# Two transformer layers on eight cores: gate and up of feed forward groups 1 to 3 by Strassen's seven products

**Profile.** The page is one execution under the profiler, slowest core; times in us unless marked ns, Lnnn a source line. Parts: engine busy times, 40 slices in busy tenths (PEclk is TensorE's granted clock), DMA queues, the critical chain, the costliest instruction groups (busy, mean ns, idle before and its releaser), DMA issues.

```text
span 2704.8 us, 35430 instructions; the slowest of 8 cores (2693.7 to 2704.8 us)
## 1 busy us (share of the span) xinstructions
PE 2627.1 (97%) x12803; PEld 1210.3 (45%) x13056; DVE 1084.4 (40%) x1681; ACT 506.6 (19%) x964; POOL 71.0 (3%) x125
## 2 busy tenths in 40 slices
PE   6999999989999999999999999999999999999999
PEld 3444444434444444444444444444544444444444
DVE  4332234567873323135523223454244432322323
ACT  4301101234442010102210110120111121011010
POOL 0000000000000000000000000000000000000000
PEclk9999999999999999999999999999999999999999
DMA  8341414333346321321734141411011372212122
GB/s 197 47 70 32 78 24 71 55 63 64 64 71 82 52 48 23 55 39 27 102 53 71 32 73 29 78 24 24 17 32 32 55 125 47 39 32 47 24 61 88
DMA packets 203863, 151.87 MB, mean 56 GB/s; under 512 B 171184, under 2 KB 171312, under 8 KB 203696
## 3 DMA queue, kind: packets, MB, share of 16 engines
q0 software_dynamic: 30064, 90.19, 20.5%
q1 hardware_dynamic: 173632, 59.40, 11.2%
HBM read 189.41 MB, written 8.39 MB: 73 GB/s over the span
## 4 chain that ended last, share of the span: by engine, by line
PE 91%; DVE 3%; DMA 3%; issue 2%; SPq 1%; DVEq 0%; ACT 0%; ACTq 0%; POOLq 0%
PE P L301 24%; PE P L270 24%; PE P L261 24%; PE P L347 5%; PE P L533 4%; PE P L521 4%; PE P L462 2%; PE P L498 2%; PE P L358 1%; DMA U<-U 1%; PE P L477 1%; DMA R<-x 1%; DVE SM L717 1%; DVE U L823 0%; DVE U L804 0%
## 5 line engine op out<-in xcount | busy, mean ns | idle before, releaser
L261 PE MATMUL P<-XT,U 128*128 128x512 bf16 x3007 | 722.2, 380 | 11.0 <-DMA U<-gu_h 2.9
L270 PE MATMUL P<-XT,U 128*128 128x512 bf16 x3012 | 721.4, 379 | 3.2
L301 PE MATMUL P<-U 128*128 128x512 bf16 x3011 | 664.1, 379 | 3.2
L741 DVE TENSOR_TENSOR U<-U,P 128x512 bf16<-128x512 bf16 x384 | 264.1, 688 | 963.1 <-PE P L270 929.6
L588 ACT ACTIVATE U<-P 128x512 bf16<-128x512 f32 x384 | 229.1, 597 | 1607.6 <-PE P L261 1604.5
L261 PEld LDWEIGHTS P<-XT,U 128*128 128x128 bf16 x3072 | 300.2, 98 | 369.0 <-issue 11.7
L270 PEld LDWEIGHTS P<-XT,U 128*128 128x128 bf16 x3072 | 300.9, 98 | 363.7 <-issue 2.7
L301 PEld LDWEIGHTS P<-U 128*128 128x128 bf16 x3072 | 300.5, 98 | 362.5
L762 DVE SCALAR_TENSOR_TENSOR R<-P,R 128x1024 f32<-128x1024 f32 x256 | 312.7, 1222 | 313.7 <-PE P L301 313.4
L347 PE MATMUL P<-U,XT 128*128 128x512 bf16 x751 | 176.4, 384 | 14.1 <-DVE U L804 10.7
L717 DVE BATCH_NORM_STATS2 SM<-R 128x6 f32<-128x512 f32 x192 | 123.1, 683 | 18.1 <-DMA R<-x 10.8
(11 more groups left out here) (72 smaller groups left out, 924.0 us busy)
## 6 DMA issues: line engine op xcount, KB each, us to landing
U<-gu_h POOLq DMA_DIRECT2D x96, 512.0 KB, 5.8
U<-dn_h POOLq DMA_DIRECT2D x16, 1536.0 KB, 13.7
R<-x SPq DMA_DIRECT2D x16, 512.0 KB, 19.0
y<-R SPq DMA_DIRECT2D x16, 512.0 KB, 2.6
U<-wv_h POOLq DMA_DIRECT2D x2, 2048.0 KB, 26.0
U<-wq_h POOLq DMA_DIRECT2D x1, 2048.0 KB, 27.5
U<-wk_h POOLq DMA_DIRECT2D x1, 2048.0 KB, 26.2
U<-wo_h POOLq DMA_DIRECT2D x1, 2048.0 KB, 17.3
```

What stands on the lines that cost most here:

```text
L261: m = e.matmul(ffn_pair(f, use)[:, 0:512], u(c + dc * 128, 128), XT[:, dc * T + b * 512:dc * T + b * 512 + 512], start=dc == 0, stop=dc == 7)
L270: m = e.matmul(ffn_pair(f, use)[:, 512:1024], u(c + dc * 128, 128), XT[:, dc * T + b * 512:dc * T + b * 512 + 512], start=dc == 0, stop=dc ...
L301: m = e.matmul(pr[:, half * 512:half * 512 + 512], u(hid(f, g, h, b) + (i % 4) * 128, 128), u(WD[f] + h * 1024 + half * 512, 512), start=h ...
L741: e.tensor_tensor(u(hid(f, *w), 512), u(TMP + (un % 3) * 512, 512), ffn_pair(f, use)[:, 512:1024], op=ALU.mult).then_inc(S["v_h"], 1)
```

**Timings so far.**

| what | before |
|---|---|
| median time of 3 runs | 2705.68 us (2704.23 to 2705.93) |
| profiled execution: its time / span of its slowest core | 2706.36 us / 2704.8 us |
| TensorE matmul busy | 2627.1 us (97%), 12803 records |
| VectorE busy | 1084.4 us (40%) |
| ScalarE busy | 506.6 us (19%) |
| GpSimd busy | 71.0 us (3%) |
| chain of waits, share of TensorE | 91% |
| granted TensorE clock, core 6 | 0.995 |

**Task.**

```python
def ffn(x, w_gate, w_up, w_down):          # weights int32, times 1/127; hidden size 3072
    h = silu(x @ wg.T) * (x @ wu.T)
    return h @ wd.T

x = x + 0.5 * ffn0(ln(x));  x = x + linear_attention(ln(x));  x = x + 0.5 * ffn0(ln(x))
x = x + 0.5 * ffn1(ln(x));  x = x + softmax_attention(ln(x)); x = x + 0.5 * ffn1(ln(x))
```

**Modification.** Groups 1 to 3 of each feed forward no longer work in units. A quad (group g, pair of chunks p, token half q) covers 256 hidden features by 1024 tokens, with the 1024 input features in two halves. It takes seven products (`m1` to `m7`, Strassen) of quarter blocks, four matmuls each, for gate and for up (`s` = 0, 1), where four units took eight such products. Sums and differences of the weights are made by GpSimd for each pair (`pool_sums`), those of `XT` by VectorE once in each feed forward (`dve_sum_x` in group 0, `dve_diff_x` in place at its end). Products that serve two results go through f32 buffers in SBUF (`SS`), with ScalarE copies and VectorE additions (`act_quad`, `dve_quad`). Group 3 now does all its quads and then its 16 down tiles; the statistics stay beside them on VectorE, and the normalising at the end of feed forwards 0, 1 and 2 moves to ScalarE (`act_apply`). Buffers move in SBUF, and the loads of later weights are reordered and split.

```diff
-        for g in (1, 2):
-            for h in range(6):
-                for b in range(4):
-                    yield g, h, b
+        for g in (1, 2, 3):
+            for p in range(3):
+                for q in range(2):
+                    yield g, p, q, "q"
             for i in range(NTL):
                 yield g, i
-        for b in range(4):
-            for h in range(6):
-                yield 3, h, b
-                if h == 0 and b:
-                    for i in range(4 * b - 4, 4 * b if b < 3 else 10):
-                        yield 3, i
-        for i in range(10, NTL):
-            yield 3, i
...
+    def pe_quad(e, f, use, w):
+        g, p, q = w[:3]
+        k, n = quad(f, g, p, q), 3 * (g - 1) + p
+        c0, c1, sums = chunk(f, 2 * p), chunk(f, 2 * p + 1), AS[f][n % 2]
+        b0, b1, bx = q * 1024, q * 1024 + 512, BX[f][q]
+        pr = (ffn_pair(f, use), ffn_pair(f, use + 1))
+        def product(out, w0, mov, start, stop):
+            for dc in range(4):
+                m = e.matmul(out, u(w0 + dc * 128, 128), mov(dc), start=start and dc == 0,
+                             stop=stop and dc == 3, skip_group_check=True)
+            return m
+        def raw(d0, b):
+            return lambda dc: XT[:, (d0 + dc) * T + b:(d0 + dc) * T + b + 512]
+        def summed(t):
+            return lambda dc: u(bx + t * 2048 + dc * 512, 512)
+        def m2(s):
+            return product(pr[s][:, 512:1024], sums[1] + s * 512, raw(0, b0), True, True)
+        def m5(s):
+            return product(pr[s][:, 0:512], sums[2] + s * 512, raw(4, b1), True, True)
+        def m1(s):
+            return product((P6, P7)[s][:, 0:512], sums[0] + s * 512, summed(0), True, True)
+        def m4(s):
+            return product(pr[s][:, 512:1024], c1 + s * 1024 + 512, raw(4, b0), False, True)
+        def m3(s):
+            return product(pr[s][:, 0:512], c0 + s * 1024, raw(0, b1), False, True)
+        def m7(s):
+            return product(pr[s][:, 512:1024], c0 + s * 1024 + 512, summed(2), False, True)
+        def m6(s):
+            return product(pr[s][:, 0:512], c1 + s * 1024, summed(1), False, True)
+        e.wait_ge(S["o_as"], 5 * (9 * f + n + 1))
+        e.wait_ge(S["v_bs"], 10 * (f + 1))
+        for s in range(2):
+            ffn_freed(e, f, use + s)
+            m2(s).then_inc(S["p_m2"], 1)
+            m5(s).then_inc(S["p_m5"], 1)
+            if k:
+                e.wait_ge(S["v_w2"], 2 * k - 1 + s)
+            m1(s).then_inc(S["p_m1"], 1)
+        for s in range(2):
+            e.wait_ge(S["a_s2"], 2 * k + s + 1)
+            m4(s)
+            e.wait_ge(S["v_s25"], 2 * k + s + 1)
+            m3(s).then_inc(S["p_c"], 1)
+        for s in range(2):
+            e.wait_ge(S[("a_sc", "v_hc")[s]], k + 1)
+            m7(s)
+            m6(s).then_inc(S["p_ms"], 1)
...
+    def act_apply(e, n):
+        p, i, q = n // 16, n % 16, n % 8
+        k = 16 * (1, 3, 4).index(p) + i
+        f = (0, 1, 2)[(1, 3, 4).index(p)]
+        e.activation(sm(C_NM + q), sm(C_MV + 2 * q), AF.Copy, scale=-1.0).then_inc(S["a_nm"], 1)
+        e.wait_ge(S["a_nm"], k + 1)
+        e.wait_ge(S["a_rs"], n + 1)
+        e.activation(sm(C_NB + q), sm(C_NM + q), AF.Copy,
+                     scale=sm(C_RS + q)).then_inc(S["a_nb"], 1)
+        e.wait_ge(S["a_nb"], k + 1)
+        if i in (2, 3):
+            e.wait_ge(S["a_ss"], 18 * (f + 1))
+        elif 4 <= i < 14:
+            x_there(e, n - 4)
+        else:
+            x_there(e, n - 2)
+        e.activation(xn_tile(n), R[:, i * D:i * D + D], AF.Identity, bias=sm(C_NB + q),
+                     scale=sm(C_RS + q)).then_inc(S["a_xn"], 1)
...
+    def act_quad(e, f, use, w):
+        g, p, q = w[:3]
+        k = quad(f, g, p, q)
+        pr = (ffn_pair(f, use), ffn_pair(f, use + 1))
+        for s in range(2):
+            x = (SXG, SXU)[s]
+            e.wait_ge(S["p_m2"], 2 * k + s + 1)
+            if g == 1 and p == 0 and q == 0:
+                e.wait_ge(S["v_h"], 24 * (f + 1))
+            if k and s == 0:
+                e.wait_ge(S["a_ss"], k)
+            elif k:
+                e.wait_ge(S["v_hs"], k)
+            e.activation(SS[:, x:x + 512], pr[s][:, 512:1024], AF.Copy).then_inc(S["a_s2"], 1)
+        e.wait_ge(S["p_c"], 2 * k + 1)
+        if k:
+            e.wait_ge(S["v_hs"], k)
+        e.activation(u(TMPS, 1024), pr[0][:, 0:1024], AF.Silu,
+                     scale=INV127).then_inc(S["a_sc"], 1)
+        e.wait_ge(S["v_gs"], k + 1)
+        e.wait_ge(S["v_hc"], k + 1)
+        e.activation(u(TMPS, 1024), SS[:, SXG:SXG + 1024], AF.Silu,
+                     scale=INV127).then_inc(S["a_ss"], 1)
...
-            if not last and g == 3 and h == 1 and b:
-                for i in range(4 * b - 4, 4 * b if b < 3 else 10):
-                    act_rs(e, 16 * (p + 1) + i)
...
+        if f < 3:
+            for i in range(13 if f == 0 else NTL):
+                act_rs(e, 16 * (FLN[f] + 1) + i)
+                act_apply(e, 16 * (FLN[f] + 1) + i)
...
+    def dve_sum_x(e, f, q, t):
+        r, c = (((0, 0), (1, 1)), ((0, 0), (0, 1)), ((1, 0), (1, 1)))[t]
+        if t == 0:
+            for i in range(8 * q, 8 * q + 8):
+                x_there(e, 16 * FLN[f] + i)
+            if f == 1:
+                e.wait_ge(S["p_wo"], 32)
+            elif f == 3:
+                e.wait_ge(S["p_pv"], 16)
+        e.tensor_tensor(ap3(U, UW, BX[f][q] + t * 2048, [[512, 4], [1, 512]]),
+                        quarter(r[0], 2 * q + r[1]), quarter(c[0], 2 * q + c[1]),
+                        op=ALU.add).then_inc(S["v_bs"], 1)
+    def dve_diff_x(e, f):
+        e.wait_ge(S["p_u"], 24 * (f + 1))
+        e.wait_ge(S["v_bs"], 10 * f + 6)
+        for q in range(2):
+            for d in range(2):
+                o, m = quarter(d, 2 * q + 1 - d), quarter(1 - d, 2 * q + 1 - d)
+                e.tensor_tensor(o, o, m, op=ALU.subtract).then_inc(S["v_bs"], 1)
+    def dve_quad(e, f, use, w):
+        g, p, q = w[:3]
+        k = quad(f, g, p, q)
+        pr = (ffn_pair(f, use), ffn_pair(f, use + 1))
+        slab = SLAB[f][p][q]
+        for s in range(2):
+            x = SS[:, (SXG, SXU)[s]:(SXG, SXU)[s] + 512]
+            w2 = SS[:, (SXG, SXU)[s] + 512:(SXG, SXU)[s] + 1024]
+            e.wait_ge(S["p_m5"], 2 * k + s + 1)
+            e.wait_ge(S["a_s2"], 2 * k + s + 1)
+            e.tensor_tensor(x, pr[s][:, 0:512], x, op=ALU.add).then_inc(S["v_s25"], 1)
+            e.wait_ge(S["p_m1"], 2 * k + s + 1)
+            e.wait_ge(S["v_s25"], 2 * k + s + 1)
+            e.tensor_tensor(w2, (P6, P7)[s][:, 0:512], x,
+                            op=ALU.subtract).then_inc(S["v_w2"], 1)
+        e.wait_ge(S["p_c"], 2 * k + 2)
+        e.wait_ge(S["a_sc"], k + 1)
+        e.tensor_tensor(u(slab + 1024, 1024), u(TMPS, 1024), pr[1][:, 0:1024],
+                        op=ALU.mult).then_inc(S["v_hc"], 1)
+        for s in range(2):
+            x0 = (SXG, SXU)[s]
+            e.wait_ge(S["p_ms"], 2 * k + s + 1)
+            e.wait_ge(S["v_w2"], 2 * k + s + 1)
+            e.tensor_tensor(bass.AP(SS, x0, [[SW, 128], [512, 2], [1, 512]]),
+                            ap3(pr[s], 1024, 0, [[512, 2], [1, 512]]),
+                            bass.AP(SS, x0 + 512, [[SW, 128], [0, 2], [1, 512]]),
+                            op=ALU.add).then_inc(S[("v_gs", "v_us")[s]], 1)
+        e.wait_ge(S["a_ss"], k + 1)
+        e.wait_ge(S["v_us"], k + 1)
+        e.tensor_tensor(u(slab, 1024), u(TMPS, 1024), SS[:, SXU:SXU + 1024],
+                        op=ALU.mult).then_inc(S["v_hs"], 1)
+    def dve_down(e, f, use, w):
+        g, i = w
+        d = 64 * f + 16 * g + i
+        rt = R[:, i * D:i * D + D]
+        e.wait_ge(S["p_dn"], d + 1)
+        e.scalar_tensor_tensor(rt, ffn_pair(f, use)[:, 0:1024], S_DOWN, rt, op0=ALU.mult,
+                               op1=ALU.add).then_inc(S["v_res"], 1)
+        if g == 3 and f < 3:
+            e.wait_ge(S["v_res"], d + 1)
+            dve_stats(e, 16 * (FLN[f] + 1) + i)
...
+                if w == (0, 0):
+                    dve_diff_x(e, f)
+                dve_down(e, f, use, w)
...
-            if not last and g == 3 and b and 1 <= h <= (4 if b < 3 else 2):
-                dve_apply(e, 16 * (p + 1) + 4 * b - 5 + h)
...
+            if b % 2 and 2 <= h <= 4:
+                dve_sum_x(e, f, b // 2, h - 2)
...
+    def pool_sums(e, f, g, p):
+        n = 3 * (g - 1) + p
+        c0, c1, sums = chunk(f, 2 * p), chunk(f, 2 * p + 1), AS[f][n % 2]
+        def part(c):
+            return ap3(U, UW, c, [[1024, 2], [1, 512]])
+        def out(t):
+            return ap3(U, UW, sums[t], [[512, 2], [1, 512]])
+        for h in (2 * p, 2 * p + 1):
+            e.wait_ge(S[f"gu{h}"], 16 * (4 * f + g + 1))
+        if n >= 2:
+            e.wait_ge(S["p_ms"], 2 * (quad(f, 1, 0, 0) + 2 * (n - 2) + 2))
+        e.tensor_tensor(out(1), part(c1), part(c1 + 512), op=ALU.add).then_inc(S["o_as"], 1)
```

(181 more changed lines are left out.)

206 lines of the change are left out of this document (95 added, 111 removed).

**Effect.** Change in run time: +4.5%.

The kernel after the change takes 2828.3 us (median of ten runs; the kernel before beside it 2705.4 us): ratio 1.0452, 95% interval 1.0441 to 1.0464. It is 4.5% slower, where 2618 us were forecast.

The account below looks back on a forecast made before the run. The prediction took TensorE to bound the kernel everywhere. From 2706 us it took 124 for saved matmuls and added 7 (quads), 20 (differences of XT) and 9 (phase ends): 2618 us, between 2592 and 2662.

Parts of the forecast that it names:

- The matmuls saved: Gate and up, groups 1 to 3: 576 fewer matmuls over four feed forwards at 0.216 us, -124 us, all on TensorE's path.
- The chain in the quad: In each 12.1 us quad, VectorE's 7.6 us and ScalarE's 3.5 us fit; 0.1 us wait on 72 quads, +7 us.
- the tight place at the first product of hidden values: In the quad: the product takes about 1.22 us, starting 0.32 us after TensorE's last matmul; eight matmuls, 1.72 us, cover it.
- The differences of XT: Ahead of the first down tile: four in-place VectorE differences, about 2.2 us each; +5 us each feed forward, +20 us.
- The phase ends: End of feed forwards 0 to 2: VectorE's 2.96 us a tile against TensorE's 2.59, ScalarE normalising before silu; +9 us.
- The rival: In the quads: GpSimd's sums stretch VectorE's 7.6 us to 14, 72 times 1.9 us, 2755 us; slower given 0.05.

**Why the prediction was wrong.**

**The main cause.** The forecast was 2618 us; the kernel took 2828 us. GpSimd's weight sums and VectorE's operations with two inputs in SBUF met at fixed places, and VectorE nearly always waited out a train of back-to-back sums. Of the 72 products that end a quad, 28 stand where a pair's sums start; 27 of them took 7.1 to 7.5 us in place of 1.2, and each such meeting put some 4.7 to 5.5 us into TensorE's time. With the sums moved away from it the kernel fell from 2828 to 2681 us; with the other meeting, at the differences of XT, taken away as well, to 2610 to 2615 us in three of five runs, 3% below the kernel before. About 214 us, then, were lost to these meetings, more than the 124 us that the seven products save. That the second SBUF input is what counts was shown by letting the last product take `up` from PSUM, which leaves out the addition of the shared product, with GpSimd's work untouched: it took 1.22 us each of 72 times, and the kernel 2679 to 2684 us in six of seven runs.

**The matmuls saved: right.** The prediction took 576 matmuls at 0.216 us, 124 us, off TensorE's path. Where no sum met VectorE a quad took 12.09 us, and with both sets of sums moved the twelve groups took 871 us against 995 before.

**The chain in the quad: right where no sum met it, and wrong as it ran.** 7.6 us for VectorE in 12.1 us was near enough (the four 1024-wide operations took 1.22 us), and the tight place at the first product of hidden values cost 0.5 us in all, not the 7 us put in. Its distance of 0.32 us between TensorE's last matmul and ScalarE counts from the start of the next matmuls (514.43); by the records the last one ended at 514.60, 0.15 us ahead of ScalarE, and nothing hangs on it. The step that failed is "I put 0.1 us of wait on each of 72 quads", as the cost of all that can go wrong there: +7 us, where 146 came. It priced VectorE's operations by their rows of before, in which GpSimd did no arithmetic at all; and it added up busy times, where the place in time decides: GpSimd's start and VectorE's last operation both hang on the same last matmul of a pair, so they meet every time that a pair's sums start there, and not now and then. The 146 us are 108 in the quads and 38 in the down tiles behind them.

**The differences of XT: too low, and by a wrong price.** This is the second step that failed: ahead of the first down tile the prediction put 5 us of wait in each feed forward for VectorE's four in-place differences, +20 us, and 69 came. The 2.2 us for one difference were scaled from the 1024-wide f32 row; alone, it took 1.22 us for 2048 columns of bf16 in SBUF, and with the weight sums moved away the four cost TensorE nothing (41.2 to 41.4 us a phase, as before). With the sums beside them the four took 16.0 us and TensorE waited 14.3 us. That the two engines may hold each other up there was said, but with no price of its own. The Trainium skill (VectorE: DVE Perf Modes, Mode 2×_1P) has two 16-bit results a cycle for such an operation; the trace agrees: 2048 columns took 1218 ns, no more than 1024 with an f32 operand (1225 ns).

**The phase ends: right in kind, too low.** At the ends of feed forwards 0 to 2, where VectorE makes statistics over 16 tiles and ScalarE normalises, the prediction put about 3 us each, +9 us. In the run with both sets of sums moved some 30 us stay against 2705 - 124 us. By the timelines 12 to 13 us of them lie in group 0 of feed forward 2, where ScalarE's first silu stands behind normalising that waits for the transposing DMA (10.0 us in the kernel after the change), so that TensorE waits 11.8 us; 12 lie in the first attention with the group behind it, whose cause no run shows, and about 5 in the last down tiles. This is read from traces; no run undid the move to ScalarE.

**A near hit that is luck.** With the meetings gone the kernel takes 2613 us, close to the 2618 forecast, but by terms that cancel: +7 and +20 came to about 0.5 and 0, and +9 to some 30.

**The rival had the right mechanism.** The prediction named GpSimd's sums holding up VectorE's operations with two SBUF inputs as the strongest way to slower, at 2755 us, and gave slower 5%. Its price was another than what came: it spread 1.9 us over all 72 quads by VectorE's work growing to 14 us. VectorE's work in a quad with a meeting did grow to about 13.9 us (7.6 + 6.3), but that quad took 17.6 us, since TensorE waited in its midst and then ran at the lower clock, and only 28 products met sums; the first down tiles were not in it. It was treated as a rare bad case, though nothing in the rows spoke against it, as nothing in them could: the kernel before had no arithmetic on GpSimd. The Trainium skill (SBUF — State Buffer, section SBUF: two separate sides) describes a lock on a port pair that VectorE and GpSimd share, with just this condition, two SBUF inputs against a GpSimd operation that reads SBUF; the run in which one input moved to PSUM agrees, 1221 ns each time beside the same sums. The same section says that whichever starts first gets the port pair for its whole instruction. The record starts do not bear this out: in 25 of the 27 long cases VectorE's record begins 0.12 to 0.15 us before GpSimd's first sum, in two 0.22 us behind it, and in all 27 it waits for three sums. What a record's start stands for was not settled.

**The clock.** The granted clock fell from 0.995 to 0.962, and one could read the loss as a slower TensorE. With the same matmuls and without the waits it is 0.990 to 0.995, so the fall was a result; part of the cost of each wait is that the matmuls behind it ran at the lower of the two levels (1.2 and not 2.4 GHz) for a while. Behind a wait of 3.70 us in a quad the granted clock was 0.50 for 3.4 us, and the quad took 17.6 us, 5.5 more than one without a wait.

**What to carry to other kernels.**

When a change puts arithmetic on an engine that had none, rows of before do not price what the others do beside it: list the VectorE operations with two SBUF inputs, ask which event starts each engine, and give the meeting its full length where it is the same event. Start GpSimd's work behind VectorE's with a semaphore, take one input from PSUM, or at least put a wait between GpSimd's operations. Here the first made 2828 us 2613 (three of five runs), the last alone 2650. A mean of 3585 ns among neighbours of 1220 is a mixture: look at least, median and greatest first.

**What was not expected of the hardware.**

- Three GpSimd additions of 128x1024 bf16, 2.12 us each and issued without waits, kept a VectorE operation with two SBUF inputs waiting through all three (7.5 us in place of 1.2). With a semaphore wait between them it waited for one (3.4 us).
- One case of the 28 went the other way without any edit. In the last group of feed forward 3 the first sum began 1.17 us ahead of VectorE's operation; that one waited for this sum only, and it was GpSimd's second sum that was held up (timeline of the kernel after the change). GpSimd's own DMA issues set these starts: in 25 of the 27 others it issues two weight loads (1.07 us) ahead of its sums, in two only one (0.71 us), here none. With one, the first sum began 0.22 us ahead of VectorE's operation (469.49 and 469.71), and VectorE still waited for three sums, 7.15 us. What decides who goes next is open.

```profile
2731.61 2.12 POOL L1269 TENSOR_TENSOR U<-U 128x1024 bf16<-128x1024 bf16 x1 [23.08 <-PE P L330]
...
2732.78 2.03 DVE L965 TENSOR_TENSOR U<-U,SS 128x1024 bf16<-128x1024 bf16 x1
2733.70 3.09 POOL L1270 TENSOR_TENSOR U<-U 128x1024 bf16<-128x1024 bf16 x1
```

- A VectorE addition or subtraction of 2048 bf16 columns, all in SBUF, took 1.22 us, no more than one of 1024 columns with an f32 operand.
